# Source-sorted rows of a graph layer: scattered into place, or gathered in sorted order

### What does this kernel compute?

```python
# layer 1: sum over edges into both ends, then four dense layers
mi = jnp.zeros_like(x).at[dst].add(e * x[src])
mo = jnp.zeros_like(x).at[src].add(e * x[dst])
h = jnp.tanh(jnp.concatenate([mi, mo, x], axis=1) @ W1 + b1)
h = jnp.tanh(h @ W2 + b2); h = jnp.tanh(h @ W3 + b3)
x = _layernorm(x + jnp.tanh(h @ W4 + b4))
# layer 2: radial weights R times spherical harmonics Y times features of src
R = relu(edge_weight[:, None] @ w1 + b1) @ w2 + b2      # 384 per edge
out = zeros.at[dst].add(msg(R, Y(edge_attr_3), x[src]))
x = _layernorm(x + out)
```

### What was edited?

The sort of `src` now comes first. The edges' other end, their own row and their weight are carried to sorted order by one-hot products on TensorE (`permute_tiles`, three products per tile), and GpSimd gathers `x` in that order (`gather_lined`), so that `placed[0]` is written by plain stores. The gathers for the `dst` rows run before that, beside the sort; the `dst` rows are scattered as before, in 196 indirect DMAs. The walk of `src` rows now runs beside the scatters of `dst` rows, with 3 first batches per group of four tiles and then 5 extra groups per 3. `hot_d` is gone; ScalarE makes these one-hots again in layer 2.

```diff
-        D_FIRST, D_EXTRA, S_EXTRA, S_FIRST = (NG * n for n in range(4))
+        S_FIRST, S_EXTRA, D_EXTRA, D_FIRST = (NG * n for n in range(4))
...
         def extra_steps(q):
-            return range(min(max(EXTRAS * (q - LAST_FIRST), 0), NG), min(max(EXTRAS * (q + 1 - LAST_FIRST), 0), NG))
+            return range(min(5 * max(q - EXTRA_FROM, 0) // 3, NG), min(5 * max(q + 1 - EXTRA_FROM, 0) // 3, NG))
...
@@ sync
+            for i in range(NG):
+                sp.wait_ge(s_pay, i + 1)
+                sp.wait_ge(s_meta, i + 1)
+                sp.dma_start(placed[0][G * i:G * i + G].rearrange("t p r -> p t r"), pay[i % 4][:, :, :]).then_inc(s_store[i % 4], 16)
+
+            all_stored(sp)
...
-            def load_hot(g):
-                h = g % 2
-                wait(sp, c_mm, g - 1)
-                sp.dma_start(oh1[h][:, :, :], hot_d[U * g:U * g + U].rearrange("t p q -> p t q")).then_inc(c_ohl[h], 16)
@@ pool
-            for i in range(2 * NG):
                 pool.wait_ge(s_pos_i, i + 1)
                 pool.wait_ge(s_pay, i + 1)
                 pool.wait_ge(s_meta, i + 1)
                 for k in range(G):
-                    place(i, k)
-                    if n < 2 * NT:
-                        gather(n)
-                        n += 1
+            for t in range(NT):
+                if 0 <= t - BURST < NU:
+                    pool.wait_ge(s_oh, t - BURST + 1)
+                gather(t)
+            pool.wait_ge(s_other, 1)
+            for i in range(NG):
+                gather_lined(i)
+            for i in range(NG, 2 * NG):
+                place(i)
@@ scalar
+            def distance(g):
+                act.wait_ge(s_rt, g + 1)
+                wait(act, s_tile, g - 1)
+                for k in range(G):
+                    ins = act.activation(tile_d[g % 2][:, k, :], iota[:, :], ACT.Abs, bias=rt_f[g % 3][:, 1, k:k + 1], scale=-1.0)
+                ins.then_inc(s_dist, 1)
+            def tile_ones(g):
+                act.wait_ge(s_dist, g + 1)
+                wait(act, s_perm, G * (g - 1))
+                act.activation(tile_oh[g % 2][:, :, :], tile_d[g % 2][:, :, :], ACT.Relu, bias=1.0, scale=-1.0).then_inc(s_tile, 1)
...
+            def away_from_3(g):
+                wait(act, c_mm, g - 1)
+                for k in range(U):
+                    t = U * g + k
+                    ins = act.activation(oh1[g % 2][:, k, :], iota[:, 0:P], ACT.Abs, bias=kr[:, t:t + 1])
+                ins.then_inc(c_away, 1)
+            def hot_3(g):
+                act.wait_ge(c_away, g + 1)
+                act.activation(oh1[g % 2][:, :, :], oh1[g % 2][:, :, :], ACT.Relu, bias=1.0, scale=-1.0).then_inc(c_oh, 1)
@@ tensor
+            def permute_tiles(g):
+                pe.wait_ge(s_sel, g + 1)
+                pe.wait_ge(s_tile, g + 1)
+                for k in range(G):
+                    t = G * g + k
+                    for v in range(3):
+                        ins = pe.matmul(psum[4 + v][:, 0:NT], sel[g % 2][:, k, v, :], tile_oh[g % 2][:, k, :], start=t == 0, stop=t == NT - 1)
+                    ins.then_inc(s_perm, 1)
@@ vector
+            def select(g):
+                dve.wait_ge(s_rt, g + 1)
+                for k in range(G):
+                    t = G * g + k
+                    wait(dve, s_perm, t - 2 * G + 1)
+                    for v, values in enumerate((val[0], val[1], ew1_c)):
+                        ins = dve.tensor_scalar(sel[g % 2][:, k, v, :], iota[:, 0:P], rt_f[g % 3][:, 0, k:k + 1], values[:, t:t + 1], ALU.is_equal, ALU.mult)
+                ins.then_inc(s_sel, 1)
+            for s in range(NG + 2):
+                if s < NG:
+                    place(s)
+                if s == 0:
+                    sort_steps(0)
+                if 0 <= s - 1 < NG:
+                    split(s - 1)
+                if s >= 2:
+                    select(s - 2)
+            dve.wait_ge(s_perm, NT)
...
+            dve.tensor_scalar(other_i[:, :], both_i[:, 0, :], OTHER - 1, None, ALU.bitwise_and).then_inc(s_other, 1)
...
-            for q in range(NG):
-                if q:
-                    payload(NG + q - 1)
-                beside(NG + q)
+            for q in range(max(NG, WALKED)):
+                if q < NG:
+                    payload(NG + q)
                 for b in first_steps(q):
                     hot_first(b)
                 for g in extra_steps(q):
-                    hot_extra(D_EXTRA + g, 0)
+                    hot_extra(S_EXTRA + g, 0)
```

More of the change, by code:

```diff
@@ L27 @@
 BC = G * P
-CHUNK = 7
-BURST, EARLY = 8, 22
+BURST, LINED = 8, 7
 U = 7
@@ L34 @@
 PAD_NODE = N + P
+OTHER = 1 << 17
 EPS = 1e-5
@@ L38 @@
 assert NT == NW and NG * G == NT and NB == NG and 2 * HT == NT and NG % 7 == 0
-assert PAD_NODE + NT * P - E <= NPAD
+assert PAD_NODE + NT * P - E <= NPAD <= OTHER and OTHER * P <= 1 << 24
 C_00 = 0.25
@@ L147, in gnn_kernel @@
         rw = sb("rw", [HID + 1, 16, 24])
+        kr = sb("kr", [P, NT])
+        permute, sb_p = scope()
+        val = ring(sb_p, "val", 2, [P, NT])
+        sel = ring(sb_p, "sel", 2, [P, G, 3, P])
+        tile_d = ring(sb_p, "tile_d", 2, [P, G, NT])
+        tile_oh = ring(sb_p, "tile_oh", 2, [P, G, NT])
+        rt_i = ring(sb_p, "rt_i", 2, [P, 2, G], I32)
+        rt_f = ring(sb_p, "rt_f", 3, [P, 2, G])
+        permute.close()
+        ordered, sb_o = scope()
+        lined = ring(sb_o, "lined", LINED, [P, G, D])
+        other_i = sb_o("other_i", [P, NT], I32)
+        both_i = sb_o("both_i", [P, 2, NT], I32)
+        part_i = sb_o("part_i", [P, 3, NT], I32)
+        part_f = sb_o("part_f", [P, 2, NT])
+        kqs = sb_o("kqs", [P, NT])
+        wjs = sb_o("wjs", [P, NT, J])
+        ordered.close()
         walks, sb_w = scope()
@@ L264, in freed, with slot_free, all_stored, all_placed @@
         def freed(eng, n):
-            if n <= S_FIRST:
+            if n <= D_FIRST:
                 wait(eng, s_wmm, n)
             else:
-                wait(eng, m_mm[0], n - S_FIRST)
-        def placed_all(c):
-            return [16 * G * len(range(h, NG * (c + 1), 4)) for h in range(4)]
+                wait(eng, m_mm[0], n - D_FIRST)
+        def slot_free(eng, i):
+            if i < NG + 4:
+                wait(eng, s_store[i % 4], 16 * len(range(i % 4, min(i, NG), 4)))
+            else:
+                wait(eng, s_place[i % 4], 16 * G * len([m for m in range(NG, i) if m % 4 == i % 4]))
+        def all_stored(eng):
+            for h in range(4):
+                eng.wait_ge(s_store[h], 16 * len(range(h, NG, 4)))
+        def all_placed(eng):
+            for h in range(4):
+                eng.wait_ge(s_place[h], 16 * G * len([m for m in range(NG, 2 * NG) if m % 4 == h]))
         def added(i):
-            return G * min(max(i - D_EXTRA, 0), 2 * NG)
-        ADDED = added(S_FIRST)
+            return G * min(max(i - S_EXTRA, 0), 2 * NG)
+        ADDED = added(D_FIRST)
         def batch(b):
@@ L317, in first_rows, with count_steps, rank_groups @@
                 sp.dma_start(to[:, k, :], placed[c][bass.ds(tiles[k], 1)].rearrange("t p r -> p (t r)")).then_inc(landed, 16)
[L320 to L331, removed]
+        AHEAD, COUNTS, RANKS = 5, 3, 2
+        HEAD = -(-(NU - AHEAD) // COUNTS)
+        RANKED = HEAD + 1 + -(-NG // RANKS)
+        FIRSTS, FIRST_FROM, EXTRA_FROM = 3, 2, 19
+        def count_steps(q):
+            return range(min(AHEAD + COUNTS * q, NU), min(AHEAD + COUNTS * (q + 1), NU))
+        def rank_groups(q):
+            return [NG + g for g in range(max(RANKS * (q - HEAD - 1), 0), min(max(RANKS * (q - HEAD), 0), NG))]
         def first_steps(q):
-            return range(min(FIRSTS * q, NG), min(FIRSTS * (q + 1), NG))
+            return range(min(FIRSTS * max(q - FIRST_FROM, 0), NG), min(FIRSTS * max(q + 1 - FIRST_FROM, 0), NG))
         def extra_steps(q):
-            return range(min(max(EXTRAS * (q - LAST_FIRST), 0), NG), min(max(EXTRAS * (q + 1 - LAST_FIRST), 0), NG))
[L339 to L344, removed]
+            return range(min(5 * max(q - EXTRA_FROM, 0) // 3, NG), min(5 * max(q + 1 - EXTRA_FROM, 0) // 3, NG))
+        WALKED = EXTRA_FROM + -(-3 * NG // 5) + 1
+        assert RANKED < NG and first_steps(EXTRA_FROM - 1).stop == NG and extra_steps(WALKED - 1).stop == NG
         WALK = (4, 5, 0, 1, 2, 3)
@@ L386, in load_extra @@
                 freed(sp, i - 5)
-                wait(sp, s_back, i - 5 - D_EXTRA if c == 0 else NG)
+                wait(sp, s_back, i - 5 - D_EXTRA)
                 sp.dma_start(pw[i % 6][:, :, :], placed[c][G * g:G * g + G].rearrange("t p r -> p t r")).then_inc(s_pw[i % 6], 16)
[L390 to L404, removed]
             for i in range(S_EXTRA, S_EXTRA + NG):
+                load_extra(i, 0)
+            all_placed(sp)
+            for i in range(D_EXTRA, D_EXTRA + NG):
                 load_extra(i, 1)
             for b in range(NB):
-                i = S_FIRST + b
+                i = D_FIRST + b
                 freed(sp, i - 5)
```

(201 more changed lines are left out.)

131 lines of the change are left out of this document (64 added, 67 removed).

### What does the profiler show before the change?

One profiled execution on the slowest core, in us unless ns is written; L12 is line 12 of the kernel. 1 busy time (PEld: TensorE's weight loads), 2 busy tenths in 40 slices (PEclk: granted clock), 3 DMA queues, 4 the chain that ended last, 5 costly groups with the idle time before them and its releaser, 6 DMA issues. The chain is left out here.

```text
span 2018.3 us, 22733 instructions
## 1 busy us (share of the span) xinstructions
PE 1246.5 (62%) x5510; PEld 865.2 (43%) x5510; DVE 1086.3 (54%) x3123; ACT 627.4 (31%) x1638; POOL 1254.0 (62%) x1315
## 2 busy tenths in 40 slices
PE   5733444222226754433314689999589999998663
PEld 1311122111114543333203556666357777777553
DVE  9844544333313334544313647777547777776576
ACT  0100000000002210000006956666344444442785
POOL 6477777777757777777773113333488877871244
PEclk8766665666669986665557989999779999999676
DMA  1011111111137864544215535455313333332586
GB/s 34 21 34 33 31 31 34 34 34 34 34 102 213 216 189 131 149 130 136 81 40 134 151 103 155 151 160 154 103 37 79 99 100 84 94 100 79 147 214 167
DMA packets 330291, 204.52 MB, mean 101 GB/s; under 512 B 32299, under 2 KB 318704, under 8 KB 330160
## 3 DMA queue, kind: packets, MB, share of 16 engines
q1 hardware_dynamic: 269008, 140.38, 26.2%
q0 software_dynamic: 35280, 49.84, 8.7%
q10 hardware_dynamic: 25872, 12.85, 2.2%
HBM read 124.03 MB, written 78.92 MB: 101 GB/s over the span
## 5 line engine op out<-in xcount | busy, mean ns | idle before, releaser
L472 POOL DMA_INDIRECT placed<-pay,pos_i x392 | 396.3, 1011 | 155.0 <-issue 135.0
L467 POOL DMA_INDIRECT gat<-in_x,key_i x392 | 395.1, 1008 | 126.8 <-issue 116.3
L1018 DVE TENSOR_TENSOR pay<-bank,wj 128x512 f32<-128x512 f32 x98 | 67.5, 689 | 446.4 <-PE bank L785 432.2
L780 PE MATMUL bank<-ident,gat 128*128 128x128 f32 x98 | 38.8, 396 | 409.8 <-DMA gat<-in_x,key_i 398.3
L514 POOL DMA_INDIRECT gat<-x_d,src_i x196 | 253.2, 1292 | 59.0 <-issue 52.0
L1100 DVE TENSOR_TENSOR res<-res,bank 128x128 f32 x588 | 168.5, 286 | 146.1 <-PE bank L827 34.2
L897 PE MATMUL bank<-prod,ident 128*128 128x280 f32 x896 | 218.3, 402 | 0.0
L827 PE MATMUL bank<-woh,pw 128*128 128x128 f32 x784 | 143.4, 349 | 110.5 <-ACT woh L629 59.2
L780 PEld LDWEIGHTS bank<-ident,gat 128*128 128x128 f32 x98 | 17.6, 180 | 431.4 <-DMA gat<-in_x,key_i 414.4
L55 ACT ACTIVATE xt<-bank 128x128 f32<-128x128 f32 x98 | 26.8, 274 | 549.4 <-PE bank L780 549.3
L897 PEld LDWEIGHTS bank<-prod,ident 128*128 128x128 f32 x896 | 171.8, 192 | 47.0 <-issue 0.6
(11 more groups left out here) (155 smaller groups left out, 2325.9 us busy)
## 6 DMA issues: line engine op xcount, KB each, us to landing
pw<-placed SPq DMA_DIRECT2D x588, 68.0 KB, 2.1
pw<-placed SPq DMA_DIRECT2D x98, 272.0 KB
xin<-in_x_t SPq DMA_DIRECT2D x98, 256.0 KB, 3.1
hot_d<-woh SPq DMA_DIRECT2D x49, 256.0 KB, 2.4
x_d<-res POOLq DMA_DIRECT2D x49, 256.0 KB, 3.8
oh<-hot_d SPq DMA_DIRECT2D x28, 448.0 KB, 4.2
placed<-pay SPq DMA_DIRECT2D x28, 448.0 KB, 5.5
out<-out ACTq DMA_DIRECT2D x49, 256.0 KB, 2.7
```

The costliest lines, as they stand in the source:

```text
L467: pool.indirect_dma_start(gat[:, t, :], None, x, bass.IndirectOffsetOnAxis(ap=key_i[:, 1 - c, t:t + 1], axis=0)).then_inc(s_gat[n // CHUNK ...
L472: pool.indirect_dma_start(placed[c].rearrange("t p r -> (t p) r"), bass.IndirectOffsetOnAxis(ap=pos_i[:, c, t:t + 1], axis=0), pay[i % 4][ ...
```

### How fast was the old version?

| What | Value |
|---|---|
| Median of 3 runs | 2017.97 us |
| Profiled execution, its own time | 2020.07 us |
| Profiled execution, span | 2018.3 us |
| Mean granted TensorE clock | 0.778 |
| GpSimd busy | 1254.0 us (62%) |
| TensorE matmul busy | 1246.5 us (62%) |
| VectorE busy | 1086.3 us (54%) |
| ScalarE busy | 627.4 us (31%) |
| VectorE additions of walked tiles into `res` (L1100) | 588 of mean 286 ns, 146.1 us idle before them |
| ScalarE, stretch 1380 to 1830 us (layer 2) | 201.30 us busy of 450 |
| TensorE, the same stretch | 423.47 us busy of 450 |

### What did the forecast say?

GpSimd's row of indirect DMAs was taken to bound the kernel until the last scatter: indices near 385 us, sorted gathers to about 650, scatters to 1010, plus 942 us behind, giving 1952 us, between 1885 and 2025 us.

### What happened to the run time?

Change in run time: -8.6%.

The kernel with the change takes 1845.01 us (median of 4 runs, 1844.06 to 1845.38) beside 2017.45 us for the kernel before: a ratio of 0.9143, 95% interval 0.9127 to 0.9159, or 172 us less. The profiled execution took 1844.83 us by its own time and spans 1843.0 us; the span before was 2018.3 us.

The account below looks back on a forecast made before the run.

Parts of the forecast that it names:

- GpSimd's row of indirect DMAs: Up to the last scatter: 784 indirect DMAs set the pace; dropping 196 scatters takes about 276 us off.
- What lies behind the last scatter: From the last scatter's landing to the kernel's end: the 942 us stay much as they are.
- ScalarE's remade one-hots: Layer 2: ScalarE was busy 201 of 450 us, so remaking the one-hots should cost little.
- the pace of the permutation: Before the sorted gathers: VectorE needs 6.3 us per four-tile group, 310 us for 49; indices stand near 385 us.
- The way to slower: Permutation: TensorE products at 567 and 421 ns, 8.5 us a group, indices 110 us later, about 2060 us; slower had 0.16.
- The sorted gathers: GpSimd, after the permutation: 196 gathers in sorted order take 261 us, to about 650 us.
- The scatters' stretch: After the sorted gathers: 17 groups at 9 us, the rest some 6.5 us, about 350 us; last landing near 1010 us.

Follow-up runs that it names:

- the run with two values: The changed kernel with the third value (edge weight) left out of the permutation, both its selection and its product: 1808.65 us, ratio 0.8952 to the kernel before.

### Why was the prediction right in kind and wrong in size?

The forecast was 1952 us, between 1885 and 2025 us; measured were 1845 us. The main cause of the outcome is the one forecast: GpSimd's row of indirect DMAs paces the kernel up to its last scatter, and the change takes 196 of its 784 entries out. With those 196 scatters put back alone, and all else of the change kept, the kernel took 2094.7 us, 249.7 us more than the changed kernel and 77 us more than the kernel before. So the scatters are worth 250 us, 1.27 us each. The prediction had priced them at 276 us, 1.41 us each, which is the old order's average with its stalls in it. The rest of the change costs 77 us of the 250: it brings 46.7 us of waiting for the sorted indices and about 75 us of stalls in front of the scatters that are left, while some 47 us of stalls of the old order are gone (an estimate: 281.8 us idle in front of 784 indirect DMAs, less 0.30 us for each).

**What lies behind the last scatter.** It was said to stay at 942 us, with ScalarE's remade one-hots at little cost. It was 942.5 us and is 942.8 us, and the first gather of layer 2 starts 377.6 us after the last scatter's landing before and 377.4 us after it now, so it held before that point and behind it. In layer 2 ScalarE went from 201 to 273 us busy of 450 us while TensorE stayed at 423 us: the added work fell into idle time.

**The step that failed: the pace of the permutation.** The prediction put "A group of four tiles then costs VectorE four ranks and twelve selections, about 6 us", 6.3 us with some splitting, and the indices near 385 us. They stand at 310.5 us, 74 us sooner, and that is 74 of the 109 us by which the span was missed. A group takes 4.65 us, so 49 groups take 228 us and not 310 us, 82 us less; some 8 us of that are lost at the start, where the first products run at 83 us and the forecast's own terms (65 us before the ranks, 310 us, and 10 us that it did not name) put them at about 75 us. Two things were wrong in the term. First, it added up recorded durations. The trace of VectorE after the change (start, us) shows instructions that begin before the one ahead has ended:

```profile
202.04 0.41 DVE L1078 SCALAR_TENSOR_TENSOR junk<-iota,w_f,bank 128x196 f32<-128x196 f32 x1
202.38 0.08 DVE L1078 DVE_READ_ACCUMULATOR junk<-iota,w_f,bank 128x1 f32 x1
202.38 0.41 DVE L1078 SCALAR_TENSOR_TENSOR junk<-iota,w_f,bank 128x196 f32<-128x196 f32 x1
...
204.37 0.59 DVE L1139 TENSOR_SCALAR sel<-iota,rt_f,val 128x128 f32<-128x128 f32 x2
204.88 0.33 DVE L1139 TENSOR_SCALAR sel<-iota,rt_f,ew_c 128x128 f32<-128x128 f32 x1
205.14 0.59 DVE L1139 TENSOR_SCALAR sel<-iota,rt_f,val 128x128 f32<-128x128 f32 x2
...
206.70 0.41 DVE L1078 SCALAR_TENSOR_TENSOR junk<-iota,w_f,bank 128x196 f32<-128x196 f32 x1
```

Ranks start 0.34 us apart, their accumulator reads within that, and three selections fill 0.77 us, so 0.26 us each where 0.35 us were counted; from the rank at 202.04 us to the next group's at 206.70 us are 4.66 us. The kernel before showed this already: its ranks were recorded with 0.41 us and started 0.34 us apart.

```profile
106.35 0.41 DVE L999 SCALAR_TENSOR_TENSOR junk<-iota,w_f,bank 128x196 f32<-128x196 f32 x1
106.69 0.08 DVE L999 DVE_READ_ACCUMULATOR junk<-iota,w_f,bank 128x1 f32 x1
106.69 0.42 DVE L999 SCALAR_TENSOR_TENSOR junk<-iota,w_f,bank 128x196 f32<-128x196 f32 x1
```

The Trainium skill, VectorE: DVE Perf Modes, section "The DRAIN you can't avoid", has the next instruction wait until the pipeline is empty, but adds that one that is not held starts earlier. The trace bears out the second half: no selection in these rows waited for the end of the one before.

Second, VectorE was not the slower one. TensorE does twelve products and four rank products a group, and its chain is unbroken (the kernel after, TensorE's timeline):

```profile
201.07 0.33 PE L828 MATMUL bank<-oh,lower 128*128 128x392 bf16 x1
201.24 0.33 PE L829 MATMUL bank<-cum,pick 113*128 113x392 bf16 x1
201.41 0.33 PE L828 MATMUL bank<-oh,lower 128*128 128x392 bf16 x1
201.57 0.33 PE L829 MATMUL bank<-cum,pick 113*128 113x392 bf16 x1
201.74 4.14 PE L838 MATMUL bank<-tile_oh,sel 128*128 128x196 f32 x24
```

The four rank products start 0.17 us apart, and the 24 records of the twelve products take from 201.74 to 205.72 us, where the next group's rank products begin: 0.166 us a record and 0.33 us a product. With a third of VectorE's selections left out and the products kept, the kernel took 1842.7 us, no less, and VectorE waited 38.5 us for TensorE; with a third of both left out it took 1808.7 us. So TensorE sets the pace here, and VectorE alone would set nearly the same (four ranks at 0.34 us and twelve selections at 0.26 us are 4.5 us, an estimate).

**The way to slower.** It had the right engine and the wrong price: twelve products at 567 ns and four at 421 ns, 8.5 us a group. Those are mean recorded durations, 567 ns that of one record where a product of floats has two, and much of their stretch ran at the lower of TensorE's two clocks (from 100 to 300 us the granted clock was 0.63 on average). In the kernel before, from 55 to 63 us, the granted clock was 0.50 (1.2 GHz):

```profile
55.83 1.65 PE L744 MATMUL bank<-ubig,tot_sb 98*113 98x196 f32 x4
57.41 0.41 PE L748 MATMUL bank<-cnt_sb,upto 49*113 49x196 bf16 x1
```

The four records of two such products take 1.58 us up to the next product's start, 0.79 us a product; the rank products of that kernel start 0.33 us apart at a granted clock of 0.50 (104 to 109 us) and 0.17 us apart at 1.00 (127 to 129 us). With these spacings of the lower clock a group's sixteen products would need about 10.8 us (an estimate: 12 times 0.79 and 4 times 0.33), more than the way to slower said. In the permutation TensorE is busy without a gap, the clock is granted at 0.99 (2.4 GHz), and the sixteen take 4.65 us. The forecast's 6.3 us counted VectorE alone and left TensorE to this rival; by that estimate the granted clock decided between them.

**The sorted gathers.** Forecast 261 us and a short lag, 265 us in all; measured 263 us from the first gather to the first scatter behind them.

**The scatters' stretch.** Forecast "about 350 us"; its terms, 17 groups at 9 us and 32 at 6.5 us, make 361 us, and its 1010 us for the last landing holds 360. Measured 326 us. The mechanism was right. Three first batches of the walk, whose loads take 3.0 us a batch, stand in VectorE's order in front of each payload (the four tiles of rows that are scattered next), and the scatters go at 8.9 us a group while they last; with one load for a batch in place of four the groups fell to 7.3 us and the kernel took 1816.1 us, 28.9 us less. The size was off in the part behind: the last 31 groups took 172 us, 5.6 us each, where 6.5 us were counted; 5.6 us of those were for four scatters at 1.41 us, and four take 5.1 us. The Trainium skill, Perfetto Trace Analysis, section "What 'DMA-bound' means", tells a kernel bound by the issuing queue, whose track is solid with DMA issues, from one bound by the DMA engines. This case agrees on the first in so far as SyncE's queue issued these loads batch after batch, five issues in every 2.9 us, with the DMA engines 78% busy, and fewer issues for the same bytes were faster.

In sum the permutation gave 74 us, the gathers 2 us and the scatters' stretch 34 us of the miss, and the end took 1 us back.

### What carries over to other kernels?

Where one queue of work is issued in program order and paces a stage, count its entries: taking out n of them is worth n times their spacing, less the waits that the new order opens inside the queue. Read the pace of an engine from start to start, never by adding recorded durations, and cost every engine of a new loop at the clock that the loop itself will get. What an engine off the pacing path took over was free here, since its idle time was there (72 us more of ScalarE in 450 us), and the 942 us behind the last entry could be carried over as they stood.

### What did the hardware show that was not expected?

- An indirect DMA of 128 rows takes GpSimd 1.26 or 1.27 us from start to start in the changed kernel, whether it gathers rows of 128 bytes or scatters rows of 544 bytes (0.955 and 0.969 us median, 0.30 us between).
- A product of 128x196 floats shows as two records of 0.33 us at a granted clock of 0.99, whose starts lie 0.166 us apart; the record's length is twice its share of the engine's time.
- One early gather of GpSimd took 8.5 us in the run with two values, where the median is 0.96 us; it held all gathers behind it up by 7.6 us. Nothing in the run says why.
